# A graph-transformer layer on one core: two of four node pairs per slot in high and low parts, compares two slots later, new order at both ends

### Which function is being tuned?

```python
# N = 50000 nodes, E = 25000 edges sorted by dst, D = 256, H = 8 heads of C = 32
q, k, v = x @ Wq + bq, x @ Wk + bk, x @ Wv + bv          # heads of 32
e     = edge_attr @ We
alpha = einsum('ehc,ehc->eh', q[dst], k[src] + e) / sqrt(C)
alpha = segment_softmax(alpha, dst)
msg   = (v[src] + e) * alpha[:, :, None]
out   = segment_sum(msg, dst) + (x @ Ws + bs)
y     = layernorm(x + out)                               # over the 256 columns, eps 1e-5
```

### What does the change do?

- In slots 0 to 43 the pairs at places 0 and 2 are split into a high part (`high_x`, ScalarE, fp32r) and a low part (`low_x`, VectorE). One buffer of two parts, `x_part`, holds one pair at a time. TensorE multiplies the parts with the split weights `w_s` in twelve fp32r products in place of four f32 ones.
- The flags of tile s-2 are compared in slot s in place of those of tile s, and the targets are loaded two slots later; the last two compares come after the slots.
- At the start the bias is loaded after the first x, TensorE's weights are ready without it, the other weights are loaded at once, they are prepared from pair 2 on in place of pair 7, one step a pair, and the first gathers start when they are done.
- At the end the order of the last squares, scalings, variances and scatters is changed on ScalarE, VectorE and GpSimd.

```diff
@@ -39,7 +39,7 @@
 RIN = 4
 RK = 2
 RD = 10
-RSAME = 10
+RSAME = 8
 RV = 8
 RMV = 3
 RZ = 36
@@ -47,6 +47,7 @@
 FLAG_STEPS = 7
 FRONT = 14
 PER_SLOT = 4
+IN_PARTS = (0, 2)
 SIGNALS = 12
 SCATTER_FROM = 48
 LATE = 11
@@ -115,6 +116,7 @@
 
 
         xT = sb("xT", [P, RX, KC, NG, P])
+        x_part = [sb(f"x_part{i}", [P, KC, 2, P], F32R) for i in range(2)]
         y = sb("y", [P, RY, NG, D])
         square = [sb(f"square{i}", [P, D]) for i in range(2)]
         ssq = [sb(f"ssq{p}", [P, NG]) for p in range(2)]
...
@@ -326,6 +331,17 @@
             p = FRONT + (s + 2) * PER_SLOT + place
             return p if s >= -2 and p < PAIR_STEPS else None
 
+        def parts_of(p):
+
+            if p is None or p // 2 >= NODE_GROUPS or p < FRONT + 2 * PER_SLOT or (p - FRONT) % PER_SLOT not in IN_PARTS:
+                return None
+            n, place = divmod(p - FRONT - 2 * PER_SLOT, PER_SLOT)
+            return n * len(IN_PARTS) + IN_PARTS.index(place)
+
+        def pair_in_parts(n):
+            slot_n, k = divmod(n, len(IN_PARTS))
+            return FRONT + (2 + slot_n) * PER_SLOT + IN_PARTS[k]
+
         def ahead_of(t):
 
             n, left_over = divmod(t - AHEAD_FROM, AHEAD_STEP)
@@ -344,20 +360,22 @@
 
 
         extras = ([("prep", n) for n in range(3)] + [("weights", n) for n in range(len(raw_weights))] +
-                  [("query", 0), ("done", 0), ("flags", 0), ("columns", 0)])
+                  [("query", 0), ("done", 0)])
         CAST_QUERY = len(raw_weights) + 1
-        EXTRAS_FROM = 7
+        EXTRAS_FROM = 2
 
         def extra(p):
             if p >= FRONT:
+                if p in (FRONT, FRONT + 2):
+                    return [("columns", 0) if p == FRONT else ("flags", 0)]
                 n, m = 1 + (p - FRONT - FLAGS_FROM) // 4, (p - FRONT - MARKS_FROM) // 2
                 if p % 4 == 0 and 1 <= n < FLAG_STEPS:
                     return [("flags", n)]
                 return [("marks", m)] if p % 2 == 0 and 0 <= m < 3 else []
-            k = (p - EXTRAS_FROM) * 2
-            return extras[k:k + 2] if k >= 0 else []
-
-        assert EXTRAS_FROM + len(extras) / 2 <= FRONT
+            k = p - EXTRAS_FROM
+            return extras[k:k + 1] if k >= 0 else []
+
+        assert EXTRAS_FROM + len(extras) <= FRONT
 
 
         assert (MARKS_FROM + 6) / PER_SLOT < LAG + 7
@@ -368,7 +386,6 @@
         @block.sync
         def _(sp):
             sp.dma_start(w_y[:], ws.rearrange("(c k) n -> k c n", k=P)).then_inc(loaded_y, 16)
-            sp.dma_start(bias_s[:], bs.partition_broadcast(P)).then_inc(loaded_y, 16)
 
             def load_x(u):
                 over(sp, node_mm, (u - RX + 1) * 2)
@@ -377,21 +394,15 @@
             def load_weights(i, w):
                 sp.dma_start(w_raw[:, :, i, :], w.rearrange("(c k) n -> k c n", k=P)).then_inc(loaded_w, 16)
 
-            def load_rest(n):
-
-                if n == 0:
-                    load_weights(0, wk)
-                    load_weights(1, wv)
-                if n == 1:
-                    load_weights(2, wq)
-                    load_weights(3, we)
-                if n == 2:
-                    for i, b in enumerate((bk, bv, bq)):
-                        sp.dma_start(bias_kvq[:, i * D:(i + 1) * D], b.partition_broadcast(P)).then_inc(loaded_w, 16)
-                if n == 3:
-                    sp.dma_start(col_i[:, 0, :], cols[:, 0, :]).then_inc(loaded_i, 16)
-                    load_flags(0)
-                    load_slots(0)
+            def load_rest():
+
+                for i, w in enumerate((wk, wv, wq, we)):
+                    load_weights(i, w)
+                for i, b in enumerate((bk, bv, bq)):
+                    sp.dma_start(bias_kvq[:, i * D:(i + 1) * D], b.partition_broadcast(P)).then_inc(loaded_w, 16)
+                sp.dma_start(col_i[:, 0, :], cols[:, 0, :]).then_inc(loaded_i, 16)
+                load_flags(0)
+                load_slots(0)
 
             def load_slots(n):
                 first, to = ((0, SLOTS_FIRST), (SLOTS_FIRST, EDGE_GROUPS))[n]
@@ -425,8 +436,6 @@
                     return
                 if u + RX < NODE_GROUPS:
                     load_x(u + RX)
-                if u < 4:
-                    load_rest(u)
                 if 2 <= u < NODE_GROUPS + 2:
                     sp.wait_ge(node_rows, u - 1)
                     sp.dma_start(out_groups[u - 2], y[:, (u - 2) % RY]).then_inc(stored[(u - 2) % RY], 16)
...
@@ -494,7 +503,7 @@
                     load_entries()
                 if s % 2 == 0:
                     load_e(s // 2 + 2)
-                if s % EG == 0 and s >= EG:
+                if s % EG == 2 and s > EG:
                     load_dst(s // EG + 1)
                 g = group_at(s, EG + LAG)
                 if g is not None:
@@ -510,6 +519,9 @@
 
             for u in range(RX):
                 load_x(u)
+                if u == 0:
+                    sp.dma_start(bias_s[:], bs.partition_broadcast(P)).then_inc(loaded_b, 16)
+            load_rest()
             for p in range(FRONT):
                 node_pair(p)
             for s in edge_slots:
@@ -580,10 +592,6 @@
                 ).then_inc(scattered[t % SIGNALS], 16)
 
             def edge_slot(s):
-                if s == -2:
-                    pool.wait_ge(prepared, 1)
-                    for t in range(RIN - 2):
-                        gather(t)
                 g = group_at(s, LAG + EG + 1)
                 if g is not None:
                     root(g)
@@ -602,15 +610,19 @@
 
             for p in range(FRONT):
                 node_pair(p)
+                if p == EXTRAS_FROM + len(extras):
+
+                    pool.wait_ge(prepared, 1)
+                    for t in range(RIN - 2):
+                        gather(t)
             for s in range(-2, TILES):
                 edge_slot(s)
 
             t = scattered_by(TILES - 1)
             for g in range(LAST - 2, LAST + 1):
-
-                for u in range(t, g * EG - 1):
+                for u in range(t, g * EG):
                     scatter(u)
-                t = max(t, g * EG - 1)
+                t = max(t, g * EG)
                 root(g)
             for u in range(t, TILES):
                 scatter(u)
@@ -652,6 +664,15 @@
                     over(act, squared, u * NG + j - 1)
                     nc.scalar.activation(square[j % 2][:], y[:, u % RY, j, :], ACT.Square,
                                          accum_out=ssq[u % 2][:, j:j + 1]).then_inc(squared, 1)
+
+            def high_x(p):
+                n = parts_of(p)
+                if n is not None:
+                    u, b = divmod(p, 2)
+                    act.wait_ge(x_in[u % RX], (u // RX + 1) * 16)
+                    if n:
+                        act.wait_ge(node_mm, pair_in_parts(n - 1) + 1)
+                    nc.scalar.copy(x_part[0][:], xT[:, u % RX, :, 2 * b:2 * b + 2, :]).then_inc(x_high, 1)
 
             def high(t):
                 if not is_tile(t):
@@ -734,13 +755,19 @@
                 if s % 2 == 0:
                     high_e(s // 2 + 1)
                 high_mv(s - 7)
+                high_x(pair_at(s, 2))
                 normalise(s - LAG - 7)
                 if pair_at(s, 1) is not None:
                     node_pair(pair_at(s, 1))
                 g = group_at(s, 7)
                 if g is not None:
                     keep_ends(g)
+                if s == TILES - 1:
+                    for t in range(DRAIN - 7, DRAIN - 4):
+                        normalise(t)
+                    square_z(DRAIN - 1)
                 copy_k(s)
+                high_x(pair_at(s + 1, 0))
                 if pair_at(s, 2) is not None:
                     node_pair(pair_at(s, 2))
 
@@ -750,24 +777,22 @@
             for s in range(-2, TILES):
                 edge_slot(s)
 
-            square_z(DRAIN - 1)
-            for t in range(DRAIN - 7, DRAIN - 4):
-                normalise(t)
             weigh(LAST)
             square_z(DRAIN)
+            normalise(DRAIN - 4)
+            normalise(DRAIN - 3)
             square_z(DRAIN + 1)
             keep_ends(LAST)
-            normalise(DRAIN - 4)
-            normalise(DRAIN - 3)
+            normalise(DRAIN - 2)
+            normalise(DRAIN - 1)
             square_z(DRAIN + 2)
             square_z(DRAIN + 3)
             act.wait_ge(t_below, 1)
             nc.scalar.activation(erun, epk, ACT.Exp, scale=SCALE).then_inc(t_p, 1)
-            normalise(DRAIN - 2)
-            normalise(DRAIN - 1)
+            for t in range(DRAIN, DRAIN + 4):
+                normalise(t)
+                square_z(t + 4)
             for t in range(DRAIN + 4, TILES):
-                square_z(t)
-            for t in range(DRAIN, TILES):
                 normalise(t)
 
         @block.vector
@@ -780,20 +805,22 @@
                 ins.then_inc(step, 1)
                 dve.wait_ge(step, made[0])
 
-            dve.wait_ge(loaded_y, 16 * 2)
+            dve.wait_ge(loaded_y, 16)
+
+
```

(59 more changed lines are left out.)

### What did one profiled run look like?

One profiled execution on the slowest core, in us unless ns is written; L12 is line 12 of the kernel. 1 busy time (PEld: TensorE's weight loads), 2 busy tenths in 40 slices (PEclk: granted clock), 3 DMA queues, 4 the chain that ended last, 5 costly groups with the idle time before them and its releaser, 6 DMA issues.

```text
span 1447.6 us, 26887 instructions
## 1 busy us (share of the span) xinstructions
PE 1285.8 (89%) x7635; PEld 1142.9 (79%) x7635; DVE 1072.1 (74%) x3321; ACT 693.6 (48%) x2255; POOL 809.3 (56%) x746
## 2 busy tenths in 40 slices
PE   7899999999999999788888888889788888878894
PEld 6688888888888888777777778778677777767783
DVE  4788878788787879576676767767667776767674
ACT  3444455555555556354454444544444454444353
POOL 1566556565565655464655546555564554656555
PEclk9999999999999999898999989999998989999897
DMA  6899887878878764232333333333332433333311
GB/s 202 279 320 317 293 280 266 281 267 287 275 270 276 273 240 144 82 102 71 107 98 103 94 99 106 113 113 94 104 120 78 127 103 106 103 98 93 99 56 48
DMA packets 107119, 238.47 MB, mean 165 GB/s; under 512 B 25183, under 2 KB 39566, under 8 KB 106972
## 3 DMA queue, kind: packets, MB, share of 16 engines
q1 hardware_dynamic: 78652, 167.40, 34.5%
q0 software_dynamic: 28320, 69.34, 15.5%
HBM read 155.96 MB, written 88.58 MB: 169 GB/s over the span
## 4 chain that ended last, share of the span: by engine, by line
PE 33%; another core or an unknown queue 10%; DVE 8%; issue 8%; ACT 2%; POOL 1%; DVEq 0%; POOLq 0%; ACTq 0%
PE bank L1244 26%; PE bank L1236 3%; PE bank L1265 1%; DVE sd L904 1%; PE bank L1266 1%; DVE e_part L911 1%; DVE q L927 1%; DVE area L1002 1%; ACT area L720 1%; DVE alpha L936 1%; DVE same L943 1%; POOL out_dram L577 1%; DVE mv_part L1009 1%; PE bank L1305 0%
## 5 line engine op out<-in xcount | busy, mean ns | idle before, releaser
L1224 PE MATMUL bank<-w_y,xT 128*128 128x256 f32 x1568 | 372.2, 383 | 16.2 <-DVEq L796 8.5
L549 POOL DMA_INDIRECT rows_in<-xrows_dram,slot x308 | 333.2, 1082 | 87.4 <-issue 83.2
L1244 PE MATMUL bank<-w_kv,sd 128*128 128x512 f32 x1176 | 337.4, 422 | 5.6 <-issue 5.4
L1224 PEld LDWEIGHTS bank<-w_y,xT 128*128 128x128 f32 x1568 | 288.0, 192 | 51.0 <-issue 8.7
L1244 PEld LDWEIGHTS bank<-w_kv,sd 128*128 128x128 f32 x1176 | 224.3, 201 | 51.0 <-issue 11.7
L577 POOL DMA_INDIRECT out_dram<-area,where x196 | 214.8, 1096 | 66.9 <-issue 57.1
L653 ACT ACTIVATE square<-y 128x256 f32<-128x256 f32 x392 | 159.8, 409 | 177.8 <-DVE var L877 96.9
L1244 PE MATMUL bank<-w_s,sd 128*128 128x256 f32 x1176 | 203.5, 307 | 32.2 <-issue 23.4
L663 ACT CAST sd<-bank 128x512 fp32r<-128x512 f32 x196 | 115.1, 587 | 222.3 <-PE bank L1236 120.9
L569 POOL TENSOR_TENSOR rstd<-vare,half 128x4 f32<-128x4 f32 x49 | 62.2, 1269 | 279.7 <-DVE vare L1035 279.2
L1244 PE MATMUL bank<-w_q,sd 128*128 128x264 f32 x1176 | 190.4, 297 | 7.6 <-issue 7.6
(11 more groups left out here) (127 smaller groups left out, 1805.5 us busy)
## 6 DMA issues: line engine op xcount, KB each, us to landing
xT<-xt_dram SPq DMA_DIRECT2D x98, 512.0 KB
out_dram<-y SPq DMA_DIRECT2D x98, 512.0 KB
eT<-et_dram SPq DMA_DIRECT2D x98, 256.0 KB
dst_all<-dst_row_dram SPq DMA_DIRECT2D x49, 256.0 KB
ahead<-rows_in SPq DMA_DIRECT2D x42, 256.0 KB, 4.8
rows_in<-ahead SPq DMA_DIRECT2D x84, 128.0 KB, 2.3
rows_in<-xrows_dram,slot POOLq DMA_INDIRECT x392
out_dram<-area,where POOLq DMA_INDIRECT x196
```

Source lines behind the costliest of these rows:

```text
L549: nc.gpsimd.indirect_dma_start(out=rows_in[:, t % RIN, i, :], out_offset=None, in_=xrows, in_offset=bass.IndirectOffsetOnAxis(ap=slot[:, t ...
L1224: ins = nc.tensor.matmul(node_bank(p)[:, i * D:(i + 1) * D], xT[:, u % RX, c, 2 * b + i, :], w_y[:, c, :], start=(c == 0), stop=(c == KC - 1))
L1244: ins = nc.tensor.matmul(to, rows[a][:, c * P:(c + 1) * P], weights[b][:, c, :], start=(first and n == 0), stop=(last and n == len(terms) ...
```

### What were the times without the change?

| what | value |
|---|---|
| time, median of 3 runs | 1443.98 us (1441.53 to 1448.21) |
| the profiled execution | 1449.43 us, span 1447.6 us |
| busy over the span | PE 1285.8, VectorE 1072.1, ScalarE 693.6, GpSimd 809.3 us |
| 12 to 40 us: TensorE busy | 23.89 of 28 us |
| 40 to 60 us: TensorE busy | 16.07 of 20 us |
| 150 to 500 us: TensorE, VectorE, ScalarE busy | 350.00, 281.33, 186.66 us; 31 slots, granted clock 1.00 |
| 660 to 1000 us (no nodes): TensorE, VectorE busy | 291.18, 243.84 of 340 us; granted clock 0.92 |
| 150 to 500 us, VectorE idle ahead of the bias add (L869) | 33.0 us, 28.7 of it released by TensorE |
| 150 to 500 us, VectorE idle ahead of the low part of the message (L1009) | 35.3 us, 31.0 of it released by ScalarE; 1.73 and 0.60 us in two slots that follow each other |
| subtraction of 128x512 with both sides in SBUF (L911), VectorE | 680 ns |

### What was predicted before the run?

TensorE bounded the kernel before; VectorE's waits for ScalarE would stretch a slot to about 13.4 us. +88 us over full and early slots, perhaps -6 at the start and -2 at the end gave 1524 us, range 1485 to 1555.

### Faster or slower?

Run time went up by 6.0%.

The changed kernel takes 1530.05 us (median of 10, 1514.14 to 1541.34) against 1441.81 us before; the ratio is 1.060, with a 95% interval of 1.055 to 1.065. It is 6% slower: 88 us, where 80 were forecast (1524 us, 1485 to 1555).

A forecast was written before the change was run, and what follows sets the result against it.

The forecast's parts named there:

- The bound moves from TensorE to VectorE: Slots sharing node and edge work: VectorE's slot becomes about 13.4 us, while TensorE then needs only 11.0 us.
- the first wait: VectorE's first subtraction waits for ScalarE's new copy: 2.1 to 2.6 us where 0.6 to 1.7 was.
- the second: VectorE's second subtraction waits for ScalarE's squares of pair 1, k and the copy: some 0.8 us more.
- The added work alone is not the cost: Two added VectorE subtractions of about 0.68 us put 1.2 us on 9.1 us a slot; waits come on top.
- The way to the other side: ScalarE and VectorE run ahead, hiding both waits; TensorE stays the bound: about 1425 us; chance of faster 0.09.
- TensorE's gain: Twelve fp32r products replace an f32 pair on TensorE: 0.13 us saved on each of 87 pairs, 11 us in all.
- The early slots: The 8 early slots: some 1.5 us more in each.
- The ends: Earlier weights fill TensorE gaps between 12 and 60 us, perhaps -6 us; the reordered end gives -2 us.
- the full slots: The 36 slots after the early ones: 2.1 us more in each.

### Why was the prediction right?

**The main cause.** The loss comes from where the new high copy stands in ScalarE's order. ScalarE did it behind the squares of a pair that VectorE had only just finished, and VectorE wanted it right behind the compare that follows, 0.9 us after the start of its bias add. VectorE waited 2.07 and 2.59 us for it in two slots that follow each other, and 0.75 and 0.60 us more for the second copy of the slot. With the first copy alone moved ahead of those squares, and no work removed, the kernel took 1457.1 us in place of 1530.05 (1443.5 before the change, timed beside it). With both copies moved and a second buffer for the high part it took 1416.46 us, 2.5% faster than before the change (1.5 to 3.4%). With the parts made in the order of the change but the pairs still multiplied in f32 it took 1541.75 us, and with all pairs f32 and no parts 1438.3 us.

**The bound moves from TensorE to VectorE: right.** The forecast made a slot of VectorE from its 9.1 us of work, 1.2 us of added subtractions, 2.35 us at the first wait and 0.8 us at the second, 13.4 us. Measured by pairs it is 13.1 us (107 pairs in 350 us), against 11.2 before. TensorE, at 100% before, was idle for 50.8 of 350 us. Over the stretch the first wait was 2.07 and 2.59 us almost every time in turn, 2.3 us on average, and the second 0.7 us on average; VectorE's work was 10.1 us a slot. So both waits came out as they had been added up from the order of ScalarE's work. The Trainium skill, "PSUM — Partial Sum Buffer", section "Engine vs sequencer instructions", says that the queues of ScalarE and VectorE are strict FIFO. By that rule a ready copy can't pass the squares ahead of it, and the trace agrees: ScalarE stood idle for 2.79 us while the copy had all it needed, and then made it at its turn, 1.60 us after the first square began.

**The added work alone is not the cost: right.** 9.1 + 1.2 us is less than the 11.2 us of a slot, and with the waits gone VectorE did it all, 330.58 us busy in 350. The subtraction of 128x512 took 692 ns on average in the changed kernel and 681 with both copies moved. The Trainium skill, "VectorE: DVE Perf Modes", section "The TRN2 errata — SBUF-src ops pay a fixed extra latency per instruction", gives 691 ns for an fp32 add of two tensors of 512 columns; the traces agree within 2%.

**The way to the other side, that the engines run ahead and hide the waits: did not happen.** VectorE's wait for the high copy was 75.8 us of 350, and its wait for TensorE fell from 28.7 to 1.5 us.

**TensorE's gain: mis-sized.** The forecast took 0.13 us a split pair, 11 us in all, from 1.54 us for four f32 products, read from their start to the start of the fp32r products behind them, and 1.41 us for twelve fp32r ones. The twelve did take 1.41 us. But the f32 pair costs 1.73 us, which is what it takes to the next start where f32 products follow it. Ahead of fp32r products 0.19 us of that stand in the row of the first of them, which is recorded as 468 ns where the five others have 278. So a split pair saves 0.32 us and a slot 0.64. With the waits removed a slot was 0.6 us shorter than before the change (10.6 against 11.2), not 0.26, and the last node rows were stored at 523.6 us in place of 542.9 us with f32 pairs and the same new start: 19 us. The early slots gave nothing of it (35 pairs from 60 to 150 us in both). In the changed kernel none of the gain shows, since TensorE waits there, so this step did not move the forecast time. The Trainium skill, "FP8 and Floating Point Precision", section "TensorE Precision Notes", counts four passes through the array for a true fp32 product. An estimate from that count, with one pass for each fp32r product, is 12/16 of the time, 0.75; measured is 1.41 of 1.73 us, 0.82. The measurement decides.

**The early slots: mis-sized.** In the 8 slots in which no messages are in flight yet the forecast took 1.5 us each. From 60 to 150 us the changed kernel did 29 pairs in 90 us, 12.4 us a slot, where the kernel before did 35, 10.3 us a slot: 2.1 us more in each.

**The ends: the start was about right, the end gave nothing.** The forecast had -6 us for the start and -2 us for the end. With the split pairs taken out again the last node rows were stored at 542.9 us in place of 550.1 us, 7 us earlier; in the medians that kernel is 5 us faster than the one before (1438.3 against 1443.5 us), which is not clear of the noise. From the last turn of gathered rows on TensorE to the end of the span it is 47.0 us before (1400.6 to 1447.6), 47.4 us without split pairs (1400.2 to 1447.6) and 47.9 us in the changed kernel (1480.3 to 1528.2). In both orders GpSimd's scatters follow each other there some 1.3 us apart, with waits for ScalarE's rows between them (up to 3.19 us before, up to 3.95 us after).

**The sum.** 1.9 us in 36 slots and 2.1 us in 8 are 85 us, less 7 us at the start, 78 us; measured are 81 us until the last node rows are stored (550.1 to 631.3) and 88 us in the medians. Slots are counted by whole pairs in a stretch, which leaves about 0.1 us a slot open, 4 us in all. The few us between 81 and 88 lie within the spread of single executions (1514 to 1541 us) and were not traced further. That the forecast came within 6 us (1524 against 1530.05) owes something to luck: by this count it had some 7 us too many in the full slots (2.1 us each) and 5 us too few in the early ones.

### What carries over to other kernels?

A copy that costs an idle engine 0.6 us can cost the kernel 2 us a turn, if it stands behind work that waits for the very engine that wants the copy. Before adding work to an engine that has time to spare, mark where in its order it stands idle and for whom, put the new work ahead of that wait, and give it a second buffer if the first one's reader would hold it back. The buffer was run only together with the move, so its own worth is not shown here. And read the price of a product where its own kind follows it, or as the change of the whole stretch: the time to the next start read 1.54 us for a pair that cost 1.73 us.

### What did the runs show of the hardware?

A product of 128x128 weights with 256 columns took 0.43 us in f32 (four of them 1.73 us, each recorded as two rows that start 0.22 us apart) and 0.12 us in fp32r (twelve in 1.41 us), both at granted clock 1.00. Where fp32r products follow f32 ones, the rows divide this time otherwise: the first fp32r product is recorded 0.19 us longer than the others, 468 ns against 278, and the f32 products read that much shorter to the next start. Whether the engine works on the two at once in that time the rows don't tell; the sum is the same. Over the whole stretch from 150 to 500 us the mean of one product of w_s is 310 ns before the change, which is one of 468 and five of 278, and 279 ns with both copies moved:

```profile
L1244 PE MATMUL bank<-w_s,sd 128*128 128x256 f32 x186 | 32.7, 310 | 0.0
```

```profile
L1297 PE MATMUL bank<-w_s,sd 128*128 128x256 f32 x198 | 28.6, 279 | 0.0
```
